# Batch 0's query projection and scores in plain float32, with the opening reordered around them

## The diff under test

For batch 0 alone, q and the scores are each one matmul on the unsplit float32 h and g; the program issues one instruction where it issued three. h has three buffers in place of two. h, q and the transposes of batch 0 are made in two halves of 256 columns. Five matmuls on zeros precede the modulation. The columns SB, CB and GB, the split of g, the normalisation of batch 1 and its transposes move behind the first scores.

```diff
+        q_f = sb("q_f", [P, PLAIN, S])          # PLAIN = 1
+        HALVES = (slice(0, HT * P), slice(HT * P, S))
 # ScalarE, ht_make
+                if b == 0:
+                    act.wait_ge(cols1_ready, 1)
+                    act.wait_ge(n0_half_transposed, 1)
+                    act.activation(ht[:, 0, HALVES[0]], a_ps[:, HALVES[0]], ACT.Identity, ...)
+                    act.wait_ge(n_transposed, 1)
+                    act.activation(ht[:, 0, HALVES[1]], o_ps[:, HALVES[1]], ACT.Identity, ...)
 ...
+                if b >= PLAIN:
+                    act.activation(ht_hi[:, b % 2], ht[:, b % 3], ACT.Copy).then_inc(ht_hi_ready, 1)
 ...
             ht_make(0)
             q_split_hi(0)
-            ht_make(1)
             for u in range(U + 1):
 ...
+                    if u == 0 and i == 1:
+                        ht_make(1)
 # VectorE
-            norm1(0, 0, T)
+            norm1(0, 0, HT)
             dve.wait_ge(modulation_mm, 1)
-            ... cols SA, CA, ca1
+            ... cols SA, CA, GA, ca1
+            norm1(0, HT, T)
             ... g_f
-            ... g_hi, g_lo; ht_split_lo(0); cols SB..GB, cb1, gate columns, norm1(1)
-            ... q_split_lo(0); layer_stats(2); gbb2; layer_mean_var(2)
+            stats1(1)
+            gate_columns(0, GA)
             def set_up(u):
                 if u == 0:
+                    dve.wait_ge(x_in[2], 16)
+                    layer_stats(0, 2, x_sb, stats1_ready, 0, T)
+                    if PLAIN == 1:
+                        g_split()
                     ht_split_lo(1)
+                    layer_mean_var(0, 2, stats1_ready, mean_var1_ready, var_eps1_ready)
+                if u == 2:
+                    ... cols SB, CB, GB, cb1, gate_columns(1, GB), gbb2
 ...
             row_max(HT * u)
+                    if u == 0:
+                        norm1(1, 0, T)
+                    if u == 1 and PLAIN == 1:
+                        q_split_lo(1)
 # TensorE
+                        pe.matmul(ps, g_f[:], ht[:, b, cs], start=True, stop=True).then_inc(q_ready, 1)
 ...
+                if b < PLAIN:
+                    pe.matmul(s_ps[n % 2][:], q_f[:, b, cs], ht[:, b], start=True, stop=True).then_inc(scores_ready, 1)
 ...
+            pe.wait_ge(filler_ready, 1)
+            filler(4, HT * P)
+            filler(1, P)
             pe.wait_ge(silu_steps, 3)
-            modulation(t_ps[0], (SA, CA))
-            n_transposes(0)
+            modulation(t_ps[0], (SA, CA, GA))
             pe.wait_ge(late_in, 16)
             pe.matmul(q_ps[:, 0:D], wq, wk, start=True, stop=True).then_inc(g_ready, 1)
-            modulation(t_ps[1], (SB, CB, GA, GB))
+            n_transposes(0)
             q_project(0)
-            n_transposes(1)
             for u in range(U + 1):
 ...
                 if u == 0:
+                    n_transposes(1)
 ...
+                if u == 1:
+                    modulation(o_ps, (SB, CB, GB))
```

More of the change, by code:

```diff
@@ L46, in adaln_attention_moe @@
     WHOLE = 96
+    PLAIN = 1
     H2_LATE = ((B - 2, 0), (B - 1, 26))
@@ L101, in adaln_attention_moe @@
         silu_s = sb("silu_s", [P, B])
-        SA, CA, SB, CB, GA, GB = range(6)
-        IN_WMOD = (0, 1, 3, 4, 2, 5)
+        SA, CA, GA, SB, CB, GB = range(6)
+        IN_WMOD = (0, 1, 2, 3, 4, 5)
         cols = sb("cols", [P, 6, B])
@@ L127, in adaln_attention_moe @@
         v_sb = n_sb
-        ht = sb("ht", [P, 2, S])
+        ht = sb("ht", [P, 3, S])
         ht_hi = sb("ht_hi", [P, 2, S], F32R)
         ht_lo = sb("ht_lo", [P, 2, S], F32R)
+        q_f = sb("q_f", [P, PLAIN, S])
         q_hi = sb("q_hi", [P, 2, S], F32R)
@@ L200, in adaln_attention_moe @@
         consts_ready = sem("consts_ready")
+        filler_ready = sem("filler_ready")
+        n0_tile_ready = sem("n0_tile_ready")
+        n0_half_transposed = sem("n0_half_transposed")
+        ht0_half_ready = sem("ht0_half_ready")
         silu_exp_ready = sem("silu_exp_ready")
@@ L274, in adaln_attention_moe, with split_count @@
         block = ctx.enter_context(nc.Block())
+        HALVES = (slice(0, HT * P), slice(HT * P, S))
         def q_pieces(b):
-            return ((q_ps[:, 0:P], slice(0, P)), (c_ps[:, P:S], slice(P, S))) if b == 0 else ((q_ps[:], slice(0, S)),)
+            return tuple(zip((q_ps[:, HALVES[0]], c_ps[:, HALVES[1]]), HALVES)) if b == 0 else ((q_ps[:], slice(0, S)),)
+        def split_count(b):
+            return b - PLAIN + 1
         def q_count(b, n):
@@ L300, in _ @@
             sp.dma_start(w2_sb, w2).then_inc(w2_in, 16)
-            sp.wait_ge(consts_ready, 6)
+            sp.wait_ge(consts_ready, 5)
             for q in (0, 32, 64):
@@ L342, in _ @@
         def _(pool):
+            pool.memset(wst[:], 0.0).then_inc(filler_ready, 1)
             pool.memset(half[:], -0.5).then_inc(consts_ready, 1)
@@ L347, in _ @@
             i.then_inc(consts_ready, 1)
-            pool.memset(wst[:], 0.0).then_inc(consts_ready, 1)
             pool.memset(rb2_sb[:], 0.0).then_inc(consts_ready, 1)
             pool.memset(euler[:], math.e).then_inc(consts_ready, 1)
-            pool.wait_ge(consts_ready, 6)
+            pool.wait_ge(consts_ready, 5)
             pool.affine_select(out=ident[:], in_=ident[:], compare_op=ALU.not_equal, fill=1.0, base=0,
@@ L420, in ht_make @@
             def ht_make(b):
-                act.wait_ge(n_transposed, b + 1)
                 if b == 0:
                     act.wait_ge(cols1_ready, 1)
[L425 to L434, removed]
+                    act.wait_ge(n0_half_transposed, 1)
+                    act.activation(ht[:, 0, HALVES[0]], a_ps[:, HALVES[0]], ACT.Identity, scale=ca1[:, 0:1],
+                                   bias=cols[:, SA, 0:1]).then_inc(ht0_half_ready, 1)
+                    act.wait_ge(n_transposed, 1)
+                    act.activation(ht[:, 0, HALVES[1]], o_ps[:, HALVES[1]], ACT.Identity, scale=ca1[:, 0:1],
+                                   bias=cols[:, SA, 0:1]).then_inc(ht_ready, 1)
+                else:
+                    act.wait_ge(n_transposed, b + 1)
+                    if b == B - 1:
+                        act.wait_ge(values_mm, 1)
+                        act.wait_ge(scores_ready, T)
+                    act.activation(ht[:, b % 3], a_ps[:], ACT.Identity, scale=ca1[:, b:b + 1], bias=cols[:, SA, b:b + 1]).then_inc(ht_ready, 1)
+                if b >= PLAIN:
+                    act.wait_ge(ht_ready, b + 1)
+                    if b >= 2:
+                        act.wait_ge(scores_ready, T * (b - 1))
+                    if b >= PLAIN + 2:
+                        act.wait_ge(ht_lo_ready, split_count(b - 2))
+                    act.activation(ht_hi[:, b % 2], ht[:, b % 3], ACT.Copy).then_inc(ht_hi_ready, 1)
             def q_split_hi(b):
@@ L438, in q_split_hi @@
                     act.wait_ge(scores_ready, T * (b - 1))
-                    act.wait_ge(q_lo_ready, b)
+                if b >= PLAIN + 2:
+                    act.wait_ge(q_lo_ready, split_count(b - 2))
                 for n, (ps, cs) in enumerate(q_pieces(b)):
                     act.wait_ge(q_ready, q_count(b, n))
-                    act.activation(q_hi[:, b % 2, cs], ps, ACT.Copy).then_inc(q_hi_ready, 1)
+                    act.activation(q_f[:, b, cs] if b < PLAIN else q_hi[:, b % 2, cs], ps, ACT.Copy).then_inc(q_hi_ready, 1)
             def exps(n):
@@ L590, in norm1 @@
                                           ALU.subtract, ALU.mult)
+                    if b == 0 and t < T - 1:
+                        i.then_inc(n0_tile_ready, 1)
                 if t1 == T:
@@ L594, in ht_split_lo, with q_split_lo @@
             def ht_split_lo(b):
-                dve.wait_ge(ht_hi_ready, b + 1)
+                dve.wait_ge(ht_hi_ready, split_count(b))
                 if b >= 2:
                     dve.wait_ge(scores_ready, T * (b - 1))
[L598 to L602, removed]
+                dve.tensor_tensor(ht_lo[:, b % 2], ht[:, b % 3], full(ht_hi[:, b % 2]), ALU.subtract).then_inc(ht_lo_ready, 1)
+            def q_split_lo(b):
+                dve.wait_ge(q_hi_ready, q_count(b, 0))
                 if b >= 2:
                     dve.wait_ge(scores_ready, T * (b - 1))
-                dve.tensor_tensor(q_lo[:, b % 2, cs], ps, full(q_hi[:, b % 2, cs]), ALU.subtract).then_inc(q_lo_ready, 1)
+                dve.tensor_tensor(q_lo[:, b % 2], q_ps[:], full(q_hi[:, b % 2]), ALU.subtract).then_inc(q_lo_ready, 1)
             def value_evict(b):
@@ L726, in _ @@
             dve.tensor_tensor(silu_s[:], silu_r[:], c_t, ALU.mult).then_inc(silu_steps, 1)
-            norm1(0, 0, T)
+            norm1(0, 0, HT)
             dve.wait_ge(modulation_mm, 1)
-            dve.tensor_copy(cols[:, SA:CA + 1], t_ps[0][:, 0:2 * B].rearrange("p (m b) -> p m b", m=2)).then_inc(cols_ready, 1)
+            dve.tensor_copy(cols[:, SA:GA + 1], t_ps[0][:, 0:3 * B].rearrange("p (m b) -> p m b", m=3)).then_inc(cols_ready, 1)
             dve.wait_ge(cols_ready, 1)
```

(109 more changed lines are left out.)

## What the kernel has to compute

```python
mod = (_silu(c) @ wmod).reshape(B, 6, 1, -1)
sa, ca, ga, sb, cb, gb = (mod[:, i] for i in range(6))
ga = (2 * (ga >= 0) - 1) * maximum(abs(ga), 0.25)      # gb likewise
h = _layernorm(x) * (1 + ca) + sa
q, k, v = h @ Wq.T, h @ Wk.T, h @ Wv.T
x = x + ga * (softmax(q @ k.T / sqrt(D)) @ v)
h = _layernorm(x) * (1 + cb) + sb
x = x + gb * ffn(h)                                    # shared expert + top-2 of 8 experts
```

## Where the time went without the edit

| quantity | value |
|---|---|
| median time | 173.72 us |
| profiled execution | 172.89 us, span 171.1 us |
| TensorE busy | 159.0 us, 93% of the span |
| VectorE busy | 144.3 us, 84% |
| ScalarE busy | 133.4 us, 78% |
| GpSimd busy | 47.9 us, 28% |
| granted TensorE clock | 1.00, all stretches |
| chain that ended last, TensorE's share | 88% |

### One profiled run, no edit

How to read it: one execution, slowest core, us unless ns; L and a number is a source line. 1 busy time by engine, 2 the same in 40 slices (tenths; PEclk the granted TensorE clock), 3 DMA queues, 4 the chain that set the end, 5 groups by cost and what they waited for, 6 DMA issues and landing times.

```text
span 171.1 us, 3030 instructions
## 1 busy us (share of the span) xinstructions
PE 159.0 (93%) x837; PEld 132.6 (78%) x837; DVE 144.3 (84%) x398; ACT 133.4 (78%) x246; POOL 47.9 (28%) x57
## 2 busy tenths in 40 slices
PE   0598899999999989999999999999999999999992
PEld 0587798999999957888878877888888888888860
DVE  1798687795997799999589998899999899989941
ACT  2048795979769999997688769979888899978842
POOL 3236264296995620000095000094000000000000
PEclk9999999999999999999999999999999999999999
DMA  6990000000000194000384010058010068010001
GB/s 190 380 372 2 0 4 0 2 0 4 0 0 0 40 309 150 0 0 4 80 262 157 0 61 0 8 205 284 4 63 0 8 216 251 23 63 4 0 0 61
DMA packets 6752, 13.72 MB, mean 80 GB/s; under 512 B 920, under 2 KB 1328, under 8 KB 6480
## 3 DMA queue, kind: packets, MB, share of 16 engines
q1 hardware_dynamic: 6736, 13.54, 23.5%
HBM read 12.42 MB, written 1.11 MB: 79 GB/s over the span
## 4 chain that ended last, share of the span: by engine, by line
PE 88%; DVE 6%; issue 2%; DMA 2%; ACT 1%; POOL 1%; DVEq 0%
PE bank L903 23%; PE bank L904 22%; PE bank L905 21%; PE bank L970 7%; PE bank L946 4%; PE bank L958 2%; PE bank L997 2%; PE bank L916 2%; DMA x_sb<-x 2%; PE bank L1008 1%; DVE stats L569 1%; PE bank L1013 1%; PE bank L1098 1%; PE bank L986 1%; DVE t_lo L848 1%
## 5 line engine op out<-in xcount | busy, mean ns | idle before, releaser
L525 ACT ACTIVATE p_sb<-bank,late_sb 128x512 f32<-128x512 f32 x72 | 49.1, 683 | 5.8 <-PE bank L905 5.2
L537 ACT ACTIVATE t_hi<-pt_sb 128x512 fp32r<-128x512 f32 x64 | 40.3, 630 | 7.0 <-DVE pt_sb L840 6.1
L848 DVE TENSOR_TENSOR t_lo<-pt_sb,t_hi 128x512 fp32r<-128x512 f32 x64 | 43.8, 684 | 1.5 <-ACT t_hi L537 1.3
L903 PE MATMUL bank<-t_hi,w_hi 128*128 128x512 f32 x72 | 29.4, 408 | 1.0 <-DVE t_lo L848 0.9
L903 PE MATMUL bank<-h_hi,w_hi 128*128 128x512 f32 x72 | 28.9, 401 | 0.0
L905 PE MATMUL bank<-h_hi,w_lo 128*128 128x512 f32 x72 | 28.5, 395 | 0.0
L904 PE MATMUL bank<-h_lo,w_hi 128*128 128x512 f32 x72 | 28.5, 395 | 0.0
L904 PE MATMUL bank<-t_lo,w_hi 128*128 128x512 f32 x72 | 28.4, 395 | 0.0
L905 PE MATMUL bank<-t_hi,w_lo 128*128 128x512 f32 x72 | 28.4, 395 | 0.0
L380 POOL TENSOR_TENSOR ex<-euler,le 128x32 f32<-128x32 f32 x2 | 12.5, 6253 | 40.6 <-DVE le L660 40.6
L840 DVE TENSOR_TENSOR pt_sb<-p_sb,wb_even 128x512 f32<-128x512 f32 x32 | 21.9, 685 | 1.8 <-ACT p_sb L525 1.8
(11 more groups left out here) (123 smaller groups left out, 256.6 us busy)
## 6 DMA issues: line engine op xcount, KB each, us to landing
wb_even<-wt_dram SPq DMA_DIRECT2D x16, 256.0 KB, 4.6
w_sb<-wt_dram SPq DMA_DIRECT2D x16, 256.0 KB, 5.4
w_sb<-w SPq DMA_DIRECT2D x2, 1152.0 KB, 7.9
x_sb<-x SPq DMA_DIRECT2D x4, 256.0 KB, 4.3
out<-x_sb SPq DMA_DIRECT2D x3, 256.0 KB, 2.0
early_sb<-early SPq DMA_DIRECT2D x1, 386.0 KB, 3.3
out<-x_sb SPq DMA_DIRECT2D x2, 128.0 KB, 1.7
late_sb<-late SPq DMA_DIRECT2D x1, 205.5 KB, 3.4
```

Source lines behind the costliest of these rows:

```text
L525: act.activation(act_sb[:, K % SL], hid_ps[K % AHEAD][:], ACT.Gelu, bias=b1[:, k // HC, k % HC:k % HC + 1]).then_inc(gelu_ready, 1)
L537: act.activation(t_hi[:, K % SL], src[:, K % SL], ACT.Copy).then_inc(t_hi_ready, 1)
L848: dve.tensor_tensor(t_lo[:, K % SL], src[:, K % SL], full(t_hi[:, K % SL]), ALU.subtract).then_inc(t_lo_ready, 1)
L903: pe.matmul(ps, lhs[0], rhs[0], start=start, stop=False)
```

## On the chip

New time over old: 0.9929, so faster.

The kernel takes 172.42 us in the median of eight runs (171.48 to 172.67), against 173.49 us for the kernel before in the eight runs beside them (172.85 to 173.91). The ratio is 0.9929, 95% interval 0.9905 to 0.9954: faster by 0.7%, about 1.2 us. The profiled execution took 171.73 us, the second shortest of the eight, with a span of 169.7 us against 171.1.

What follows compares the result with a forecast made beforehand. Bound by a chain of short steps to the first softmax, then TensorE from about 21 us. Of 4.7 us at the first row maximum, 2.2 remain at batch 1's scores; plain products' 0.6 mostly hidden: 171.4 us, range 169.8 to 173.2.

Steps and rivals of the forecast that it cites:

- the direction and the path: Whole kernel: faster, chance 0.86; through a chain of short steps to the first softmax, then TensorE from about 21 us.
- TensorE is full from 21 us, so the change is worth what it moves that stream: TensorE busy 8.66 of 9.00 us from 21 to 30 us; the gain is how far that stream moves forward.
- The first row maximum at 10.0 us instead of 14.67: Batch 0 opening: columns and h at 8.3, q at 9.3, first scores at 9.8, gate columns until 10.0 us.
- Most of it is given back through the moved VectorE work: Between row maxima: 1.1 us normalisation, 0.6 splitting g, 0.7 ht_lo of batch 1 return most of 4.7 us.
- The mean and variance of batch 2 end near 15.1 us, so the scores of batch 1 start at 19.1: 2.2 us gained: VectorE, then GpSimd, to batch 2's transposes at about 18.7; scores of batch 1 at 19.1 instead of 21.34 us.
- The next term: GpSimd, from batch 2's mean and variance to normalised batch 2: 3.6 us, as from 14.47 to 18.05 before.
- A plain product costs more, 0.90 us against 0.77: TensorE, batch 0, 512 columns: plain against split product; 0.6 us over five products, mostly hidden.
- The filler lifts the rate early: TensorE opening: four 128-column transposes take 1.12 us, 0.28 each against 0.11 per pass later; filler assumed to lift this.
- The way to the other side: the rate isn't held through a sparse opening: TensorE opening: plain products cost 1.8 us each and, with moved columns in VectorE's way, 174.2 us; slower, chance 0.07.

## Afterwards

### Why the prediction was right about the direction and the path, and too large

The main cause of the 1.2 us: batch 0's plain products take the split steps out of the path to the first row maximum (rounding of h, its low part, the low part of q, and the waits for them). With everything else of the change in place, the split of g back ahead of them, and five more matmuls on zeros to keep TensorE at its fast rate, putting these steps back moved the first row maximum from 10.46 to 12.48 us and the time from a ratio of 0.9929 to 1.0017. The early fast rate is needed just as much: without the five matmuls on zeros (the filler) the new order with plain products gave 0.9998. Neither pays by itself: plain products in the old order gave 0.9992, the filler alone 0.9973. Whether the new order is needed beside these two isn't shown, since no run had plain products and filler in the old order.

Point by point:

- **TensorE is full from 21 us, so the change is worth what it moves that stream.** Right. The scores of batch 1 started 1.58 us earlier, the first expert product 1.57 us earlier, the span ended 1.4 us earlier. Of the 1.58 us, 0.56 is idle time of TensorE that is gone: before, it waited until 21.24 us for the low part of batch 1's q, which after the change is done at 17.80. The prediction didn't name this wait.
- **The first row maximum at 10.0 us instead of 14.67.** Nearly right: 10.46. The chain to it no longer starts at the load of x but at that of the modulation weights (3.70 us to landing, 4.88 us into the span), and then goes through three modulation columns (1.03 us). I had taken the columns and both halves of h to be ready at 8.3 us; the second half of h was ready at 8.69. And I had given the first scores 0.5 us behind q (9.3 to 9.8), less than the 0.90 that I named myself for a plain product; they took 0.99.
- **Most of it is given back through the moved VectorE work.** Right. From the first row maximum to the scores of batch 1 the kernel before needs 6.67 us (14.67 to 21.34), the kernel after 9.30 us (10.46 to 19.76). With three of the four moved normalisations left out, 0.76 us less, the scores of batch 1 came 0.76 us earlier than in a kernel whose first row maximum started at the same time.
- **The mean and variance of batch 2 end near 15.1 us, so the scores of batch 1 start at 19.1: 2.2 us gained.** This is the term that was mis-sized. They ended at 15.91 us: VectorE makes them after the low part of batch 1's h, and that stands at the end of a chain of h of batch 1 (0.79), its rounding (0.64) and the subtraction (0.69), which ended at 15.41; 0.46 of the 0.8 us came with the later first row maximum, and 0.26 with the first of the four moved normalisations, which took 0.60 us instead of 0.34 while GpSimd's multiply ran beside it. The next term was off the other way, by luck: GpSimd took 3.33 us from the mean to the normalised batch 2, not 3.6, since its last step took 1.04 us instead of 1.37. The scores of batch 1 started at 19.76: 1.58 us gained instead of 2.2. That GpSimd's path is the limit was right by less than 0.1 us: it ended at 19.24, and TensorE's own work behind batch 1's h, with the moved modulation columns at its end, at 19.20. The prediction hadn't priced that second path.
- **A plain product costs more, 0.90 us against 0.77.** Right in kind. Two passes of 0.43 us on 512 columns are 0.86, against 0.70 for three passes of 0.23. The Trainium skill (FP8 and Floating Point Precision, section TensorE Precision Notes) counts four passes through the array for true float32. The trace agrees: two instructions of 0.43 us, each about twice the 0.23 of a float32r one. Two of the five products, q (1.29 us) and the first scores (0.99), lie on the path to the first row maximum and aren't hidden; there a split version of the first scores at the fast rate took as long, 0.97 us.
- **The filler lifts the rate early.** Right in the profiled execution, where q takes 1.29 us, against 2.05 without the filler, but not in every execution: with the same filler, q took 1.99 us in the profiled execution of the kernel with one tile normalised, and in the old order the passes stayed slow until about 14 us. The Trainium skill (TensorE: Matmul & The Clock Gate, section What's actually happening) says that where the rate rises depends on where the first matmuls fall and varies between runs; the different outcomes of one filler (1.29 and 1.99 us) agree with it. The eight runs of the kernel after span 171.48 to 172.67 us. The two shortest, 171.48 and 171.73 us, are near what I predicted (171.4); the median is not. I took one price for the rate where there are two outcomes.
- **The start and the spread.** Four of the eight runs of the kernel after show a mean granted clock of 0.987 to 0.99 (172.11 to 172.57 us), so the rate was lost somewhere in them; the other four show 1.00, two of them the shortest and two at 172.48 and 172.67. That the rate makes the spread is not shown, and it can't be all of it: the kernel before, without a filler, spreads as widely: in the 44 runs of it beside the experiments, 28 took 172.67 to 173.32 us and 16 took 173.72 to 174.05, with none between. The forecast also started from a time in the upper of these groups, 173.72; beside the kernel after, the kernel before took 173.49.
- **The way to the other side: the rate isn't held through a sparse opening.** It didn't come about in the profiled execution with plain products. Without the filler their passes were slow up to 10.8 us, and the time was that of the kernel before, not 174.2. It did come about with the split ones: a kernel with the new order and batch 0 split left TensorE idle for 2.09 us, the granted clock fell to 0.50, and it took 1.0078 of the time before.

What stays open: the time moved less (1.2 us) than the scores of batch 1 in the two profiled executions (1.58), with an interval of 0.8 to 1.65 us that just holds it. What splits the runs of one kernel into groups isn't known. And a shorter path through GpSimd would by itself gain next to nothing here, since TensorE's own path ends 0.04 us before it; what both would give, with the modulation columns (0.73 us) moved elsewhere, wasn't tried.

### What to carry to other kernels

Where a full engine waits behind a chain of short steps, arithmetic with fewer steps can win though each of its instructions costs more; but time won at the head of the chain counts only at the point where the full stream begins, so follow the moved work to that point before you add it up. Parts of a change can each be worth almost nothing alone and something together, as the filler and the plain products here: test them by leaving one out, not only by adding one. When two paths start at the same step and end together, shortening one of them gains nothing: look for the step that they share. One profiled execution may be one of the shortest of its kernel, so set its time beside the median before you take a gain from its trace. Work that leaves TensorE idle early can cost a second time through its rate, so keep the gaps in mind when you price its instructions.

### What the runs showed of the hardware

- The granted clock of the profile doesn't show a slow start. In the kernel before it is 1.00 in all stretches, yet four 128-column transposes take 1.12 us at 7.29 and 0.44 us at 20.35. It did show a fall after a fast stretch: 1.00, then 0.50 from about 9 to 15.5 us, where TensorE sat idle from 7.9 to 10.0 us after a fast start.
- Five matmuls on zeros, 4.2 us of TensorE's time just before the real work, were followed by fast passes in one profiled execution and by slow ones in another of the same program up to there (q in 1.29 and in 1.99 us).
- Without a filler the rate rose at about 10.8 us in the new order, at about 14 in the old one, and only at about 16.4 in the old order with plain products. How busy TensorE was doesn't explain it: from 5.4 us to that rise it was busy for 4.97 of 5.40 us in the first and 9.98 of 10.80 (to 16.2 us) in the last.
- A VectorE normalisation of 128x128 took 0.60 us beside a GpSimd multiply of 128x512 and 0.34 us without one. The low part of batch 1's h took 1.17 us in the kernel before, beside two GpSimd instructions of that size, and 0.69 us in the kernel after with GpSimd idle. That the two engines hold each other up fits this; no run tested it alone.
